# A four-layer graph network on one core: sums copied out ahead of the next chunk's blanks, weight loads moved into the second chunk

**Trace summary.** How to read it: one execution, slowest core, us unless ns; L and a number is a source line. 1 busy time by engine, 2 the same in 40 slices (tenths; PEclk the granted TensorE clock), 3 DMA queues, 4 the chain that set the end, 5 groups by cost and what they waited for, 6 DMA issues and landing times.

```text
span 3995.3 us, 83936 instructions
## 1 busy us (share of the span) xinstructions
PE 3087.5 (77%) x26848; PEld 1830.6 (46%) x26848; DVE 3138.9 (79%) x6059; ACT 1776.8 (44%) x4120; POOL 2245.8 (56%) x2221
## 2 busy tenths in 40 slices
PE   0054588787878779999878599999977699999876
PEld 0022344343446644455447345545456355555464
DVE  6597588887888778888878588888877688888775
ACT  4302234444444635555435445555445345554444
POOL 6302437777775037777763137777761167777750
PEclk9996798898989989999999799999989899999987
DMA  7002677777786145555662245556660355556640
GB/s 208 16 0 71 226 252 243 236 248 247 255 276 232 33 136 183 174 181 192 202 225 80 66 153 180 171 184 198 209 228 18 108 177 184 172 190 204 207 162 33
DMA packets 237971, 675.66 MB, mean 169 GB/s; under 512 B 83870, under 2 KB 101002, under 8 KB 234826
## 3 DMA queue, kind: packets, MB, share of 16 engines
q1 hardware_dynamic: 126673, 426.42, 32.2%
q0 software_dynamic: 78400, 192.26, 15.7%
q10 hardware_dynamic: 32618, 54.15, 3.9%
HBM read 523.47 MB, written 153.60 MB: 169 GB/s over the span
## 4 chain that ended last, share of the span: by engine, by line
PE 24%; issue 23%; DVE 20%; POOL 13%; DMA 11%; ACT 5%; ACTq 3%; DVEq 1%; POOLq 0%; SPq 0%
PE bank L1867 11%; POOL rows L926 10%; DMA rows<-table,lists 9%; PE bank L1855 5%; PE bank L1952 3%; DVE scr L1434 3%; DVE scr L1423 2%; DVE accL L1502 2%; POOL accL L882 1%; PE bank L1937 1%; DVE accL L1498 1%; DVE RE L1213 1%; DVE scr L1421 1%; POOL accL L969 1%; DMA accL<-in_dst,scr 1%
## 5 line engine op out<-in xcount | busy, mean ns | idle before, releaser
L926 POOL DMA_INDIRECT rows<-table,lists x1828 | 1860.2, 1018 | 887.3 <-issue 508.2
L1867 PE MATMUL bank<-RE,split 125*64 125x482 bf16 x15600 | 1781.5, 379 | 245.0 <-ACT scr L631 239.7
L1867 PEld LDWEIGHTS bank<-RE,split 125*64 125x64 bf16 x15600 | 912.9, 113 | 1012.7 <-ACT scr L631 261.9
L648 ACT ACTIVATE bank<-bank 128x964 f32<-128x964 f32 (+1 forms) x676 | 625.8, 926 | 1120.8 <-DVE scr L1423 802.9
L1855 PE MATMUL bank<-RE,split 127*64 127x482 bf16 x7800 | 922.3, 373 | 188.9 <-DVE scr L1432 93.5
L1423 DVE TENSOR_TENSOR scr<-scr,bank 128x964 f32<-128x964 f32 x624 | 693.5, 1111 | 165.1 <-PE bank L1855 149.4
L667 ACT ACTIVATE split<-rows,masks 128x128 f32<-128x128 f32 x1828 | 596.5, 390 | 484.9 <-DMA rows<-table,lists 300.7
L1855 PEld LDWEIGHTS bank<-RE,split 127*64 127x64 bf16 x7800 | 444.3, 111 | 576.8 <-DVE scr L1434 112.0
L1434 DVE TENSOR_TENSOR scr<-scr,bank 128x964 f32<-128x964 f32 x624 | 692.3, 1109 | 6.6 <-ACT bank L648 4.0
L1497 DVE TENSOR_TENSOR accL<-accL,rows 128x192 f32<-128x192 f32 (+2 forms) x664 | 225.4, 339 | 251.1 <-DMA rows<-table,lists 248.1
L1502 DVE TENSOR_TENSOR accL<-accL,split 128x384 f32<-128x384 f32 (+2 forms) x664 | 345.3, 520 | 6.0 <-ACT split L667 4.8
(11 more groups left out here) (292 smaller groups left out, 2658.5 us busy)
## 6 DMA issues: line engine op xcount, KB each, us to landing
RE<-ohd SPq DMA_DIRECT2D x395, 602.5 KB
RE<-by_chunk SPq DMA_DIRECT2D x130, 602.5 KB
ohd<-RE SPq DMA_DIRECT2D x130, 602.5 KB, 4.2
rows<-table,lists POOLq DMA_INDIRECT x1828
left<-accL POOLq DMA_DIRECT2D x20, 1280.0 KB
dense_d<-scr ACTq DMA_DIRECT2D x104, 241.0 KB
split<-dense_d ACTq DMA_DIRECT2D x16, 625.0 KB, 6.2
table<-accL SPq DMA_DIRECT2D x18, 448.0 KB
```

Source lines behind the costliest of these rows:

```text
L648: nc.scalar.activation(got, got, ACT.Abs).then_inc(S["g_abs"], 1)
L926: nc.gpsimd.indirect_dma_start(ring[:, b * GC + k, :], None, table, bass.IndirectOffsetOnAxis(ap=lists[:, c:c + 1], axis=0)).then_inc(col_ ...
L1867: ins = nc.tensor.matmul(SB[h * D:(h + 1) * D, 0:CH], split[0:NP, k, q, h * D:(h + 1) * D], columns_of(k, NP), start=k == 0 and q == 0, st ...
```

**Timings so far.**

| | us |
|---|---|
| median of three runs | 3985.97 |
| the three runs | 3998.06, 3982.54, 3985.97 |
| the profiled execution | 3997.34 |
| its span, first to last instruction | 3995.3 |

**Reference program.**

```
msg  = concat(h[src], h[dst]) @ WM + bM
s    = segment_sum(msg, dst);  mean_sq = segment_sum(msg * msg, dst) / deg
mx, mn = segment_max(msg, dst), segment_min(msg, dst)
agg  = concat(mean, mx, mn, std, var, s)
hu   = (concat(h, agg, agg * amp, agg * att) @ WU + bU) / sqrt(n)
h    = relu(batchnorm(leaky_relu(batchnorm(hu) @ Wmix + bmix) + h)) + h
```

**Change tried.** Five edits:

- `FIRST_SPAN` becomes (80, 630).
- `evacuate(c - 1)` stands ahead of `turn_blanks(c, 0)`.
- `load_weights` takes a part number instead of running whole ahead of chunk 0. It is called once in each of the 13 quads of chunk 1, after the blanks of the quad and ahead of its masks; each part issues two loads, the last part one. The 25 loads are the same.
- On VectorE the largest height (`tall`) is taken ahead of the first splits, and the row (`row_of_falls`) after the first step of the second half's splits.
- On TensorE `bound_down` runs ahead of the first sums; `bound_up` writes bank 3 instead of bank 1 and waits until all table copies are done. The first sums no longer wait for these; quad 1 does. Quad 0's products wait only for the stored row, quad 1's for `lower`.

```diff
--- before.py
+++ after.py
@@ -117,7 +117,7 @@
 SLOT_COLS = [sum(w for _, _, w in COL_GROUPS[b::RING_G]) for b in range(RING_G)]
 
 COL_SPAN = (56, 634)
-FIRST_SPAN = (100, 622)
+FIRST_SPAN = (80, 630)
 SUM_LAG = 6
 GM_RING = 3
 
@@ -687,24 +687,30 @@
                         ins = nc.scalar.copy(spl(m)[:, a, :, 0, :], t4[:, a, :, :])
                     ins.then_inc(S["hi_done"], 1)
 
-                def load_weights(l):
-
-                    wait(act, "w_free", l + 1)
+                def load_weights(part):
+
+
+                    if part == 0:
+                        wait(act, "w_free", l + 1)
+                    one = lambda v: v.rearrange("l k n -> (l k) n")
+                    if part == len(PAIRS) + 9:
+                        nc.scalar.dma_start(W[:, W_BM:W_BM + D], bM[ds(l, 1), :].to_broadcast([P, D])).then_inc(S["w_rest"], 16)
+                        return
                     for h in range(2):
                         r = slice(64 * h, 64 * h + 64)
-                        one = lambda v: v.rearrange("l k n -> (l k) n")
-                        nc.scalar.dma_start(W[r, W_BB + 64 * h:W_BB + 64 * h + 64], one(WM[ds(l, 1), 64:128, :])).then_inc(S["w_rest"], 16)
-                        nc.scalar.dma_start(W[r, W_U0 + 64 * h:W_U0 + 64 * h + 64], one(WU[ds(l, 1), 0:64, :])).then_inc(S["w_rest"], 16)
-                        nc.scalar.dma_start(W[r, W_MIX + 64 * h:W_MIX + 64 * h + 64], one(Wmix[ds(l, 1), :, :])).then_inc(S["w_rest"], 16)
-                        for c, pair in enumerate(PAIRS):
+                        if part < 3:
+                            o, v = ((W_BB, WM[ds(l, 1), 64:128, :]), (W_U0, WU[ds(l, 1), 0:64, :]), (W_MIX, Wmix[ds(l, 1), :, :]))[part]
+                            nc.scalar.dma_start(W[r, o + 64 * h:o + 64 * h + 64], one(v)).then_inc(S["w_rest"], 16)
+                        elif part < 3 + len(PAIRS):
+                            c = part - 3
                             agg_w = WU[ds(l, 1), 64:64 + 3 * AGGS * D, :].rearrange("l (s k f) n -> (l k f) s n", s=3, k=AGGS)
-                            k0 = pair[h] * D
+                            k0 = PAIRS[c][h] * D
                             nc.scalar.dma_start(W[r, W_U + c * 192:W_U + (c + 1) * 192].rearrange("p (s n) -> p s n", s=3),
-                                         agg_w[k0:k0 + D, :, :]).then_inc(S["w_rest"], 16)
-                        with nc.allow_non_contiguous_dma(reason="one value per partition"):
-                            for o, v in ((C_BMIX, bmix), (C_GT, gamma_t), (C_BT, beta_t), (C_GO, gamma_o), (C_BO, beta_o), (C_BU, bU)):
+                                                agg_w[k0:k0 + D, :, :]).then_inc(S["w_rest"], 16)
+                        else:
+                            o, v = ((C_BMIX, bmix), (C_GT, gamma_t), (C_BT, beta_t), (C_GO, gamma_o), (C_BO, beta_o), (C_BU, bU))[part - 3 - len(PAIRS)]
+                            with nc.allow_non_contiguous_dma(reason="one value per partition"):
                                 nc.scalar.dma_start(W[r, o:o + 1], v[ds(l, 1), :].rearrange("l (k n) -> (l k) n", n=1)).then_inc(S["w_rest"], 16)
-                    nc.scalar.dma_start(W[:, W_BM:W_BM + D], bM[ds(l, 1), :].to_broadcast([P, D])).then_inc(S["w_rest"], 16)
 
                 def clear_sums(part):
 
@@ -746,21 +752,23 @@
                 if span is FIRST_SPAN:
                     for m in range(BATCHES):
                         store_table(m)
-                load_weights(l)
                 for c in range(NCH):
                     due = {}
                     for g in range(NG):
                         if group_at(g, span) // TILES == c:
                             due.setdefault(group_at(g, span) % TILES // QUAD, []).append(g)
                     for i in range(QUADS):
+                        if c > 0 and i == 0:
+                            evacuate(c - 1)
                         turn_blanks(c, i)
                         if c == 0 and i >= QUADS - 3:
                             clear_sums(i - QUADS + 3)
                         if c > 0 and i == 0:
-                            evacuate(c - 1)
                             cross_halves(c - 1)
                         if c > 0 and i == 2:
                             store_chunk(c - 1)
+                        if c == 1:
+                            load_weights(i)
                         for g in due.get(i, []):
                             if g == 0 and span is FIRST_SPAN:
                                 act.wait_ge(S["listed"], 4)
@@ -1388,23 +1396,32 @@
                         for a in some:
                             ins = nc.vector.tensor_tensor(r4[:, a], t4[:, a], spl(m)[:, a, :, 0, :], ALU.subtract)
                         step(ins)
+                        if m == 0 and some == (1,):
+                            row_of_falls()
                         for a in some:
                             ins = nc.vector.tensor_copy(spl(m)[:, a, :, 1, :], r4[:, a])
                         step(ins)
                         for a in some:
                             ins = nc.vector.tensor_tensor(spl(m)[:, a, :, 2, :], r4[:, a], spl(m)[:, a, :, 1, :], ALU.subtract)
                         ins.then_inc(S["split_done"], 1)
-                        if m == 0 and some == (0,):
-                            wait(dve, "h_next", (l + 1) * BATCHES)
-                            nc.vector.tensor_reduce(height, heights[:, :], AX.X, ALU.max).then_inc(S["raise_v"], 1)
-                            wait(dve, "raise_v", l * RAISING + 1)
-                            nc.vector.tensor_scalar(tallest[:, :], height, MARGIN, None, ALU.mult).then_inc(S["raise_v"], 1)
                         if m == 0 and some == (1,):
-                            wait(dve, "raise_ps", l * 2 + 1)
-                            falls = bank[0][0:1, 0:P].rearrange("p (a f) -> p f a", a=2).unsqueeze(1).to_broadcast([1, 2, D, 2])
-                            nc.vector.tensor_reduce(raise_row[:, :].rearrange("p (c f) -> p c f", c=2), falls, AX.X, ALU.max).then_inc(S["raise_v"], 1)
                             wait(dve, "raise_ps", l * 2 + 2)
-                            nc.vector.tensor_scalar(lower, bank[1][:, 0:1], -1.0, None, ALU.mult).then_inc(S["raise_v"], 1)
+                            nc.vector.tensor_scalar(lower, bank[3][:, 0:1], -1.0, None, ALU.mult).then_inc(S["raise_v"], 1)
+
+                def tall():
+
+
+                    wait(dve, "h_next", (l + 1) * BATCHES)
+                    nc.vector.tensor_reduce(height, heights[:, :], AX.X, ALU.max).then_inc(S["raise_v"], 1)
+                    wait(dve, "raise_v", l * RAISING + 1)
+                    nc.vector.tensor_scalar(tallest[:, :], height, MARGIN, None, ALU.mult).then_inc(S["raise_v"], 1)
+
+                def row_of_falls():
+
+
+                    wait(dve, "raise_ps", l * 2 + 1)
+                    falls = bank[0][0:1, 0:P].rearrange("p (a f) -> p f a", a=2).unsqueeze(1).to_broadcast([1, 2, D, 2])
+                    nc.vector.tensor_reduce(raise_row[:, :].rearrange("p (c f) -> p c f", c=2), falls, AX.X, ALU.max).then_inc(S["raise_v"], 1)
 
                 def quad(i):
 
@@ -1524,6 +1541,7 @@
                         if numbers:
                             compare(0)
                             compare(1)
+                        tall()
                         parts(0)
                     for c in chunks:
                         for i in range(QUADS):
@@ -1830,10 +1848,9 @@
 
                         if first and i % 2 == 0:
                             wait(pe, "split_done", finished(l, i // 2) if i else l * (BATCHES + 1) + 1)
-                            if i == 0:
-                                wait(pe, "t_ev", (l + 1) * BATCHES)
                         if first and i == 1:
                             wait(pe, "split_done", finished(l, 0))
+                            wait(pe, "t_ev", (l + 1) * BATCHES)
                         for k in steps_of(i):
                             if k % RING == 0:
                                 if stored:
@@ -1846,8 +1863,9 @@
 
                         arrived(i)
                         if first and i == 0:
+                            wait(pe, "raise_st", l * 16 + 16)
+                        if first and i == 1:
                             wait(pe, "raise_v", (l + 1) * RAISING)
-                            wait(pe, "raise_st", l * 16 + 16)
                         wait_at(pe, "g_used", n + i + (1 if i < QRING else 2 if i < QUADS - 1 else -8))
                         for k0 in steps_of(i)[::2]:
                             for q in range(3):
@@ -1870,6 +1888,7 @@
                                 ins.then_inc(S["dense_done"], 1)
 
                     if first:
+                        bound_down()
                         arrived(0)
                         sums(0)
                         bound_up()
@@ -1889,9 +1908,9 @@
                 def bound_up():
 
 
-                    bound_down()
```

(3 more changed lines are left out.)

**Predicted.** GpSimd's issue of gathers was taken to bound the streams in layers 1 to 3. Layer 0 gave 61 us and layers 1 to 3 30 each, 90: 151 off 3986 makes 3835, range 3785 to 3900.

**After the run.** The kernel now needs 3.7% less time.

The changed kernel took **3840.51 us** (median of four runs, 3835.84 to 3844.47) beside 3988.34 for the kernel before on the same chip (four runs, 3982.54 to 3998.06): a ratio of 0.9627, 95% interval 0.9603 to 0.965. The forecast was 3835, in a range of 3785 to 3900. The profiled execution took 3838.29 us, its span 3836.1, 159.2 less than the span before; the mean granted clock of TensorE rose from 0.924 to 0.951.

What follows compares the result with a forecast made beforehand.

Steps and rivals of the forecast that it cites:

- The bound: In the stream of 444 gathers of layers 1 to 3, GpSimd works over 98% of the time, 1.289 us a gather.
- the signs that the prediction named: Blanks directly after splits, almost no TensorE idle on the copy, shorter first GpSimd waits, streams of 579 and 650 us, gather mean unchanged.
- Weight loads: Moved to the second chunk: first blanks 24.4 us earlier in layer 0, 21.7 in others, 89.5 together; cost 1 a layer.
- The moved copy: At chunk changes: 5.3 us before each stream; inside, half of GpSimd's true waits for VectorE, 4 a layer, 16 in layer 0.
- Layer 0's span: First group from position 100 to 80: stream starts 19.6 us earlier; later end, 622 to 630, costs nothing.
- The bound's edit: Input bound ahead of the splits: costed at nothing, hidden behind ScalarE's split copies; without that cover 2 us a layer.
- Only the weight stall counts: Rival, chance 0.10: only the loads' 89.5 us are saved, the streams' start being set elsewhere than by the chunks; 3896.
- The second chunk gives back: Rival, chance 0.09: ScalarE becomes the bound in the second chunk and 5 to 21.7 us a layer return; centre 3885.
- All true waits go: Rival, chance 0.13: GpSimd's true waits go whole, 32 + 24.8 us, and 8.3 at first changes; 192 saved, 3794.
- TensorE is the bound: Rival, chance 0.01: TensorE's 239.7 us idle and its half rate count beside the 89.5, 444 us saved; 3542.
- It doesn't do what it says: Rival, chance 0.02: the copy still waits for ScalarE and something else holds the first blanks; 3986.
- The gathers slow down: Rival, chance 0.04: denser VectorE work makes gathers take 1.106 us instead of 0.984, layer 0's as much more; 4052.

Runs made afterwards that it cites:

- fewer_sums: The changed kernel with TensorE's sums over two of the three bf16 parts, 100 of 450 matmuls a chunk left out: 3847.78 us.
- fewer_gathers: The changed kernel with at most two gathers a group, 316 of 457 a layer, other engines' work the same: 3607.01 us.
- weights_first: The changed kernel with all 25 weight loads issued again ahead of chunk 0: 3913.02 us.
- before_copy_first: The kernel before with one edit, the copy of the sums ahead of the next chunk's first blanks: 3956.15 us beside 3987.05.
- first_span_old: The changed kernel with FIRST_SPAN at (100, 622) again: 3859.81 us.
- copy_after_blanks: The changed kernel with the copy of the sums behind the next chunk's first blanks again: 3877.82 us.
- bound_old: The changed kernel with the old order of the input bound (largest height after the first splits, two small products after the first sums, bank 1): 3842.35 us.
- groups_30_640: The changed kernel with COL_SPAN (30, 640) for (56, 634) and FIRST_SPAN (60, 636) for (80, 630): 3800.27 us.
- groups_20_634: The changed kernel with COL_SPAN (20, 634) for (56, 634) and FIRST_SPAN (52, 630) for (80, 630): 3758.88 us.

**Why the prediction was right.**

**The bound** held. Time follows the gathers, not TensorE's idle time: 182 us of that went between before and after, the streams gave 33. fewer_sums took TensorE's work away for nothing, fewer_gathers took GpSimd's away for 233 us, and the copy's place was worth 11 us in the twelve later chunks under the bound and 69 without it. Of the signs that the prediction named, the streams came at 581, 575, 577 and 653 us for 579 and 650, and the first long waits shrank by 52.5, 21.6, 25.5 and 24.8 us for 49 and three times 27. The idle time on the copy is the one that did not come as named.

**Weight loads**, forecast 89.5: the blanks came 87.7 earlier, and undoing the move cost 72.5. In weights_first the blanks came 81 us later, not 87.7, as the 25 issues took 20 us a layer there, and the streams were 6.4 shorter. Their cost in the second chunk, taken at 1 a layer, is nothing, the lower bound: weights_first has the same way from blanks to stream. ScalarE was busy 27.1 of 51.0 us there with them. The upper bound, 5 a layer, rested on a misread row: three L702 in 5.31 us are not 1.8 us each but one of 3.29 beside 1.11 and 0.61, and in the second chunk all 24 took 0.60 to 0.67.

**The moved copy**, forecast 5.3 before each stream and 16 + 12 of true waits inside. Before the streams layers 2 and 3 gave 6.0 and 5.2; layer 1 gave 2.0. This term I had carried over from layer 2 to layer 1 unread. Layer 1's VectorE had idled 2.88 us before its L1423, not 5.32. True waits fell by 12.0, 6.4, 7.2 and 5.8, 31.4 against 28: "half" was too low in layers 1 to 3 (12 forecast, 19.4 measured) and too high in layer 0. What causes the waits left is not shown. Copy first alone, on the kernel before, gave 31.

**Layer 0's span**, forecast 24.8 with its change of chunk: measured 24.1. Undone alone it cost 19.3. "As the tail hangs on the last gather, that costs nothing" can't be held against the runs of layer 0: its tail is 38.1 to 40.5 us with the old span in three kernels (before, before_copy_first, first_span_old) and 39.9 to 40.8 with the new one in five (after, weights_first, copy_after_blanks, bound_old, fewer_sums). As a rule it fails: groups_30_640, with the ends 6 positions later still, has tails 4 to 6 us longer in each of layers 1 to 3, where the last store meets the loads of the dense rows. The stream gained 9.9 where 13 was forecast.

**The bound's edit**, forecast at nothing: 1.8 us, inside what runs differ by.

**The sum** was 151 and came out at 159.2 (147.8 between the medians): loads +2.2 (87.7 + 4 given back, less 89.5), the start of layer 1 -3.3, the streams +8.2, tails +1.0, the rest under 1. So the forecast came as near as it did in part by luck: its errors have both signs, the largest 8 us.

**The rivals.** Only the weight stall counts: refuted, copy and span give 37 and 19. The second chunk gives back: refuted. All true waits go: 31.4 of 56.8 went. TensorE is the bound: refuted for layers 1 to 3 by fewer_sums; it comes next, 45.9 us a chunk. It doesn't do what it says: refuted, the copy is over before the products and the blanks stand directly behind the splits. The gathers slow down: the means are unchanged to 6 ns though VectorE is denser. The Trainium skill (SBUF — State Buffer, Who interferes with whom) says that a VectorE instruction in a two-port mode holds GpSimd out of the shared ports and that tensor_tensor has no such mode. With 130 compares in layer 0 before and after, and 1.106 us a gather both times, nothing here speaks against it. It is not shown either: the transfer engines are busier in layer 0 too (0.79 against 0.59), and no run took the two apart.

**What to carry to other kernels.**

An engine's idle time is worth what the engine that bounds would wait less: find, stage by stage, the one without breaks, and count a removed stall in full only ahead of it. The same move of one copy was worth 37 us here and 84 to 95 with the bound lifted, so a change that looks spent is worth timing again once another bound falls. When a stream of issues bounds, start it earlier (82 us more here) before making anything beside it faster; and before its end is moved later, look at which transfers the last one will meet.

**What the runs showed of the hardware that I had not expected.**

- TensorE with a third of its sums left out was granted less clock, a mean of 0.907 against 0.951, and 0.88 in layer 0's stream against 0.95. Between the two levels of 1.2 and 2.4 GHz that is more time at the lower one. What the engine did before: it stood idle for the copy 102.4 us instead of 57.5, and 431.1 instead of 163.5 ahead of products whose bank VectorE had yet to free. The work saved came back as idle time and a slower clock.
- Twenty-five DMA issues in a row held ScalarE's next activation up by 20 us, 0.8 each in the mean: most took 0.5 to 0.7 us, one early one in each layer 2.8 to 3.6. Singly, behind an activation, an issue can cost nothing: at 2217.57 in the changed kernel one of 0.50 us lies beside an L648 that runs to 2217.92, and L639 starts at 2217.94.
- Gathers in a row cost GpSimd 0.94 us at the least and 0.98 to 1.01 in the mean of a stream in layers 1 to 3, with 0.30 between two that wait for nothing. The mean was highest, 1.00 to 1.01, where the groups began earliest (groups_20_634).
